# Causal mask added by VectorE, head outputs stored by query tile, and out-of-range slots left to the gather's bound

**Profiler page.** How to read it: one execution, slowest core, us unless ns; L and a number is a source line. 1 busy time by engine, 2 the same in 40 slices (tenths; PEclk the granted TensorE clock), 3 DMA queues, 4 the chain that set the end, 5 groups by cost and what they waited for, 6 DMA issues and landing times. The chain is left out here.

```text
span 2056.7 us, 35458 instructions
## 1 busy us (share of the span) xinstructions
PE 1920.3 (93%) x10338; PEld 1594.2 (78%) x10338; DVE 1463.7 (71%) x2588; ACT 1142.9 (56%) x2414; POOL 680.1 (33%) x523
## 2 busy tenths in 40 slices
PE   4999999969999999999999999999997999978998
PEld 2678878758888878888788788888886888866776
DVE  6767777447777767777777777787776667637664
ACT  1345544246666656666566666666665777742111
POOL 1047711062111422110611115212104676647642
PEclk9999999979999999999999999999998999999999
DMA  5233322131121111221212211111215899978995
GB/s 205 95 118 121 119 101 100 62 118 53 50 75 42 57 43 50 65 69 36 59 42 66 64 42 56 47 49 33 88 42 174 296 313 309 308 224 270 274 236 158
DMA packets 145269, 243.09 MB, mean 118 GB/s; under 512 B 27106, under 2 KB 68194, under 8 KB 140644
## 3 DMA queue, kind: packets, MB, share of 16 engines
q1 hardware_dynamic: 94288, 141.41, 21.3%
q10 hardware_dynamic: 35988, 62.11, 9.6%
q0 software_dynamic: 14848, 37.81, 6.5%
HBM read 173.96 MB, written 67.31 MB: 117 GB/s over the span
## 5 line engine op out<-in xcount | busy, mean ns | idle before, releaser
L835 ACT ACTIVATE pt_hi<-p_tr 128x512 fp32r<-128x512 f32 (+3 forms) x640 | 341.7, 534 | 316.4 <-PE p_tr L976 307.3
L905 DVE TENSOR_TENSOR pt_lo<-p_tr,pt_hi 128x512 fp32r<-128x512 f32 (+3 forms) x640 | 389.7, 609 | 156.6 <-ACT pt_hi L835 151.6
L821 ACT ACTIVATE prob<-p_s,neg_max 128x512 f32<-128x512 f32 (+3 forms) x640 | 396.9, 621 | 70.3 <-DVE neg_max L898 31.4
L893 DVE TENSOR_REDUCE chunk_max<-p_s 128x1 f32<-128x512 f32 (+2 forms) x576 | 357.6, 621 | 69.0 <-PE p_s L956 62.0
L976 PE MATMUL p_tr<-cst,prob 128*128 128x128 f32 x2176 | 345.7, 274 | 6.5 <-issue 6.2
L976 PEld LDWEIGHTS p_tr<-cst,prob 128*128 128x128 f32 x2176 | 269.2, 141 | 67.3 <-issue 7.4
L73 PE MATMUL p_o<-pt_hi,v_hi 128*128 128x512 f32 (+3 forms) x640 | 285.4, 446 | 30.6 <-DVE head_out L923 28.3
L750 POOL TENSOR_TENSOR q_hi<-pair_raw,cst 128x512 fp32r<-128x512 f32 x64 | 82.5, 1288 | 680.6 <-PE p_s L956 606.3
L951 PE MATMUL p_s<-k_hi,q_hi 128*128 128x512 f32 (+3 forms) x640 | 239.5, 374 | 17.8 <-POOL k_lo L753 14.0
L955 PE MATMUL p_s<-k_lo,q_hi 128*128 128x512 f32 (+3 forms) x640 | 245.6, 384 | 0.0
L956 PE MATMUL p_s<-k_hi,q_lo 128*128 128x512 f32 (+3 forms) x640 | 236.8, 370 | 0.0
(11 more groups left out here) (203 smaller groups left out, 3808.0 us busy)
## 6 DMA issues: line engine op xcount, KB each, us to landing
pair_raw<-in_wgu SPq DMA_DIRECT2D x32, 1024.0 KB, 8.1
qk_heads<-t SPq DMA_DIRECT2D x80, 256.0 KB, 2.9
pair_raw<-qk_heads SPq DMA_DIRECT2D x80, 256.0 KB, 3.3
inv_cols<-inverse_sums ACTq DMA_DIRECT2D x64, 256.0 KB, 3.2
o_heads<-head_out ACTq DMA_DIRECT2D x64, 256.0 KB, 2.4
pair_raw<-o_heads SPq DMA_DIRECT2D x16, 1024.0 KB, 11.1
dn_raw<-in_wdn ACTq DMA_DIRECT2D x30, 512.0 KB, 5.9
expert_rows<-rows_out ACTq DMA_DIRECT2D x32, 384.0 KB, 4.1
```

What stands on the lines that cost most here:

```text
L821: nc.scalar.activation(prob[:, m % HU, 0:w], p_s[:, m % SRING, 0:w], ACT.Exp, bias=neg_max[:, row % NRING:row % NRING + 1], accum_out=chun ...
L835: nc.scalar.activation(pt_hi[:, m % PRING, x:TG], p_t[:, m % TRING, x:TG], ACT.Copy)\
L893: v.tensor_reduce(chunk_max[:, row % NRING, c:c + 1], s, AX.X, ALU.max).then_inc(max_chain, 1)
L905: v.tensor_tensor(pt_lo[:, m % PRING, x:TG], p_t[:, m % TRING, x:TG], pt_hi[:, m % PRING, x:TG].bitcast(F32), ALU.subtract).then_inc(pt_re ...
```

**Timings so far.**

| what | value |
| --- | --- |
| time, median of three (lowest to highest) | 2065.48 us (2059.22 to 2068.67) |
| the profiled execution's own time, and its span | 2058.47 us, 2056.7 us |
| TensorE busy, its weight loads busy | 1920.3 us (93%), 1594.2 us (78%) |
| VectorE, ScalarE, GpSimd busy | 1463.7 us (71%), 1142.9 us (56%), 680.1 us (33%) |
| loads of head outputs in `combine`: number, size, median from issue to landing | 16, 1024 KB, 11.1 us |
| stores of head outputs in `attend` | 64, 256 KB, 2.4 us |
| gathers of expert rows in `combine`: number, mean on GpSimd | 96, 1271 ns |
| bytes moved | 243.09 MB, mean 118 GB/s |

**Computes.**

```python
xn = _layernorm(x)
...
scores = jnp.einsum('bgjtd,bjsd->bgjts', q, k) * scale
scores = jnp.where(mask[None, None, None], scores, -jnp.inf)
wei = jax.nn.softmax(scores, axis=-1)
out = jnp.einsum('bgjts,bjsd->bgjtd', wei, v)
s = out.transpose(0, 3, 1, 2, 4).reshape(B, T, H * HD) @ Wo + bo
...
valid = pos < CAP
...
w_slot = jnp.where(valid, topk_w.reshape(-1), 0.0)
y = yb[eid, pos] * w_slot[:, None]
routed = y.reshape(-1, K, Hd).sum(axis=1)
...
x = x + s * _silu(routed + shared)
```

**Patch.** The queries are scaled by a negative factor, so that row maxima become minima and the exponential takes scale -1. The mask product is gone from TensorE; on the diagonal chunk one VectorE instruction adds +1e30 in place in PSUM and takes the minimum, instead of the plain reduction. The head outputs lie in memory as tile, row, head, query, so that a tile's load reads 8 KB in one piece for each partition (512 bytes before), and a store writes pieces of 512 bytes (2 KB before). Slots of assignments beyond the capacity stay out of range, where they were set to row 0 before, and the gather skips them; both buffers are zeroed once ahead of the gathers.

```diff
-QSCALE = HEADS ** -0.5
+QSCALE = -HEADS ** -0.5
...
-            link(v.tensor_tensor(dk[:, :, :], dk[:, :, :], held, ALU.mult))
             link(v.tensor_copy(keep["slot"][:, :, :], dk[:, :, :]))
...
-                                         bias=neg_max[:, row % NRING:row % NRING + 1],
+                                         bias=row_min[:, row % NRING:row % NRING + 1], scale=-1.0,
...
-                    nc.scalar.dma_start(d["o"][bass.ds(KV * g + j, 1), :, r * TG:(r + 1) * TG].rearrange("a p n -> p a n"),
-                                        head_out[:, n % 2:n % 2 + 1, :]).then_inc(out_stored[n % 2], 16)
+                    nc.scalar.dma_start(d["o"][4 * r:4 * r + 4, :, bass.ds(KV * g + j, 1), :].rearrange("i p a q -> p i (a q)"),
+                                        head_out[:, n % 2, :].rearrange("p (i q) -> p i q", i=4)).then_inc(out_stored[n % 2], 16)
...
+                    if c < r:
+                        v.tensor_reduce(part, s, AX.X, ALU.min).then_inc(min_chain, 1)
+                        return
+                    masked = lambda into, floor: v.tensor_tensor_reduce(s, s, mask[:, TG - width(r, i, c):TG], 1.0, floor,
+                                                                        ALU.add, ALU.min, into)
                     if r == 0:
-                        v.tensor_reduce(nm, s, AX.X, ALU.max, negate=True).then_inc(max_ready, 1)
+                        dve.sem_inc(diagonal_seen, 1)
+                        masked(least, 3e38).then_inc(min_ready, 1)
                         return
-                    v.tensor_reduce(chunk_max[:, row % NRING, c:c + 1], s, AX.X, ALU.max).then_inc(max_chain, 1)
-                    if c == r:
-
-                        made = (HU - UNITS[0]) * (4 * j + g) + BEFORE[r] - UNITS[0] + (i + 1) * (r + 1)
-                        dve.wait_ge(max_chain, made)
-                        v.tensor_reduce(nm, chunk_max[:, row % NRING, 0:r + 1], AX.X, ALU.max, negate=True).then_inc(max_ready, 1)
+
+                    made = (HU - 2 * UNITS[0]) * (4 * j + g) + sum(4 * n + (n > 1) * 4 for n in range(1, r)) + i * (r + (r > 1))
+                    dve.wait_ge(min_chain, made + r)
+                    dve.sem_inc(diagonal_seen, 1)
+                    if r == 1:
+                        masked(least, chunk_min[:, row % NRING, 0:1]).then_inc(min_ready, 1)
+                        return
+                    masked(part, 3e38).then_inc(min_chain, 1)
+                    dve.wait_ge(min_chain, made + r + 1)
+                    v.tensor_reduce(least, chunk_min[:, row % NRING, 0:r + 1], AX.X, ALU.min).then_inc(min_ready, 1)
...
                     nc.tensor.matmul(out, q_hi[:, a], k_hi[:, keys], start=True, stop=False)
-                    if c == r:
-
-                        nc.tensor.matmul(p_s[:, m % SRING, w - P:w], ident_r[:, :], mask_r[:, :], start=False, stop=False)
...
-                sp.dma_start(o_raw[:, b, :, :], d["o"].rearrange("h p n -> p h n")[:, :, bass.ds(t * P, P)]).then_inc(o_loaded[b], 16)
+                sp.dma_start(o_raw[:, b, :, :], d["o"][bass.ds(t, 1)].rearrange("a p h n -> p (a h) n")).then_inc(o_loaded[b], 16)
...
+            pool.wait_ge(cleared, 2)
             with pool.Fori(0, NT // 2) as i:
...
+            for b in range(2):
+                v.memset(chosen[:, b, :, :], 0.0).then_inc(cleared, 1)
             next_slots(0, 0)
...
-        "o": nc.dram_tensor("o_heads", (HEADS, P, T), F32).ap(),
+        "o": nc.dram_tensor("o_heads", (NT, P, HEADS, P), F32).ap(),
```

More of the change, by code:

```diff
@@ L53, in constant_table @@
     t[:, C_ID:C_ID + P] = np.eye(P)
-    t[:, C_MASK:C_MASK + P] = np.triu(np.full((P, P), -1e30), 1)
+    t[:, C_MASK:C_MASK + P] = np.triu(np.full((P, P), 1e30), 1)
     t[:, C_UPPER:C_UPPER + P] = np.triu(np.ones((P, P)), 1)
@@ L639, in attend @@
         pt_hi, pt_lo = sb("pt_hi", [P, PRING, TG], F32R), sb("pt_lo", [P, PRING, TG], F32R)
-        chunk_max, neg_max = sb("chunk_max", [P, NRING, 4]), sb("neg_max", [P, NRING])
+        chunk_min, row_min = sb("chunk_min", [P, NRING, 4]), sb("row_min", [P, NRING])
         chunk_sum, row_sum = sb("chunk_sum", [P, NG, 4, NG]), sb("row_sum", [P, NG, 4])
@@ L644, in attend @@
         head_out = sb("head_out", [P, 2, TG])
-        ident_r, mask_r = sb("ident_r", [P, P], F32R), sb("mask_r", [P, P], F32R)
+        mask = sb("mask", [P, TG])
         cst = keep["cst"]
@@ L648, in attend @@
         p_s, p_t, p_o = ps("p_s", [P, SRING, 512]), ps("p_tr", [P, TRING, 512]), ps("p_o", [P, 512])
-        const_ready = sem("const_ready")
+        mask_ready, diagonal_seen = sem("mask_ready"), sem("diagonal_seen")
         q_loaded = [sem(f"q_loaded{r}") for r in range(NG)]
@@ L655, in attend @@
         q_split, k_split, v_split = sem("q_split"), sem("k_split"), sem("v_split")
-        scores_ready, max_chain, max_ready, exp_done = sem("scores_ready"), sem("max_chain"), sem("max_ready"), sem("exp_done")
+        scores_ready, min_chain, min_ready, exp_done = sem("scores_ready"), sem("min_chain"), sem("min_ready"), sem("exp_done")
         bank_filled, pt_hi_ready, pt_ready = sem("bank_filled"), sem("pt_hi_ready"), sem("pt_ready")
@@ L819, in exp @@
                     if c == 0:
-                        act.wait_ge(max_ready, 64 * j + row + 1)
+                        act.wait_ge(min_ready, 64 * j + row + 1)
                     nc.scalar.activation(prob[:, m % HU, 0:w], p_s[:, m % SRING, 0:w], ACT.Exp,
-                                         bias=neg_max[:, row % NRING:row % NRING + 1],
+                                         bias=row_min[:, row % NRING:row % NRING + 1], scale=-1.0,
                                          accum_out=chunk_sum[:, r, i, c:c + 1]).then_inc(exp_done, 1)
@@ L878, in _ @@
             v = nc.vector
-            v.tensor_copy(mask_r[:, :], cst[:, C_MASK:C_MASK + P]).then_inc(const_ready, 1)
-            v.tensor_copy(ident_r[:, :], ident).then_inc(const_ready, 1)
+            v.memset(mask[:, 0:TG - P], 0.0).then_inc(mask_ready, 1)
+            v.tensor_copy(mask[:, TG - P:TG], cst[:, C_MASK:C_MASK + P]).then_inc(mask_ready, 1)
+            dve.wait_ge(mask_ready, 2)
             dve.sem_inc(out_ready, 2)
@@ L888, in chunk @@
                     s = p_s[:, m % SRING, 0:width(r, i, c)]
-                    nm = neg_max[:, row % NRING:row % NRING + 1]
+                    least = row_min[:, row % NRING:row % NRING + 1]
+                    part = chunk_min[:, row % NRING, c:c + 1]
+                    if c < r:
[3 more added lines that the diff above has]
+                                                                        ALU.add, ALU.min, into)
                     if r == 0:
-                        v.tensor_reduce(nm, s, AX.X, ALU.max, negate=True).then_inc(max_ready, 1)
+                        dve.sem_inc(diagonal_seen, 1)
+                        masked(least, 3e38).then_inc(min_ready, 1)
                         return
-                    v.tensor_reduce(chunk_max[:, row % NRING, c:c + 1], s, AX.X, ALU.max).then_inc(max_chain, 1)
-                    if c == r:
-                        made = (HU - UNITS[0]) * (4 * j + g) + BEFORE[r] - UNITS[0] + (i + 1) * (r + 1)
-                        dve.wait_ge(max_chain, made)
-                        v.tensor_reduce(nm, chunk_max[:, row % NRING, 0:r + 1], AX.X, ALU.max, negate=True).then_inc(max_ready, 1)
+                    made = (HU - 2 * UNITS[0]) * (4 * j + g) + sum(4 * n + (n > 1) * 4 for n in range(1, r)) + i * (r + (r > 1))
[7 more added lines that the diff above has]
+                    v.tensor_reduce(least, chunk_min[:, row % NRING, 0:r + 1], AX.X, ALU.min).then_inc(min_ready, 1)
                 def unit(g, r, k):
@@ L934, in _ @@
         def _(pe):
-            pe.wait_ge(const_ready, 2)
             pe.sem_inc(scores_ready, SCORE_CREDIT)
@@ L1062, in _ @@
                 sp.wait_ge(gu_ready, E + b + 1)
-                sp.dma_start(o_raw[:, b, :, :], d["o"].rearrange("h p n -> p h n")[:, :, b * P:(b + 1) * P]).then_inc(ahead_loaded, 16)
+                sp.dma_start(o_raw[:, b, :, :], d["o"][b]).then_inc(ahead_loaded, 16)
             sp.wait_ge(x_psum, E + CR)
@@ L1306, in combine @@
         weight_ready, slot_ready, turned = sem("weight_ready"), sem("slot_ready"), sem("turned_c")
+        cleared = sem("chosen_cleared")
         o_hi_ready, o_ready, s_done = sem("o_hi_ready"), sem("o_ready"), sem("s_done")
```

**Predicted.** The prediction took TensorE to limit attention (483 of 500 us busy) and, after the change, combine. Its terms, 24 + 19 - 3 = 40 us less, gave 2025 us, with a range of 2004 to 2048 us.

**After the run.** Change in run time: -1.6%.

The changed kernel takes 2029.53 us, median of 4 runs (2027.96 to 2031.48). Runs of the kernel before beside it took 2063.58 us. The ratio is 0.9835, with a 95% interval of 0.9809 to 0.9861: 34 us less. The profiled execution after has a span of 2028.5 us, 28.2 less than the one before.

A forecast was written before the change was run, and what follows sets the result against it.

The forecast's parts named there:

- 24 us for attention: Attention: taking 256 mask products off TensorE saves 24 us, counted from 28 because some may return as waits.
- 19 us for the last stage: Combine, the last stage: with TensorE as the limit, 15 tiles take 177 us instead of 196, 19 us less.
- 3 us lost to the zeroing: Last stage: zeroing the two buffers delays the first gathers by some 3 us.
- A mask product is worth 0.11 us of TensorE: Attention: the next product starts 0.11 us after the mask product, so 256 of them are worth 28 us.
- 24 of the 28 us arrive: Attention: of 28 us of mask products, 24 us are counted as gain, as some may return as waits.
- The masked minimum costs VectorE no more than the reduction: Attention, VectorE: no extra time expected; a two-input subtraction with full output takes 690 ns at 512 columns, the reduction 689.
- In the last stage TensorE becomes the limit: Combine: TensorE stops waiting for head loads and limits at about 11.8 us a tile, 19 us less over 15 tiles.
- The 196 us that the forecast read from two stretches: Combine before the change: 15 tiles in stretches of 90 and 106 us, at 12.1 and 13.9 us a tile.
- The change halves the gathered rows and makes the load contiguous: Combine: half of a tile's 1.5 MB of gathered rows goes and its 1 MB head load becomes contiguous.
- Zeroing the two buffers delays the first gathers by 3 us: Start of the last stage: zeroing both buffers holds back the first gathers by some 3 us.

**Why the prediction was right, and where its steps were not.**

The kernel became faster for two reasons. Attention, which TensorE limits, fell from 1120.9 to 1101.6 us, as 256 mask products left TensorE. The last stage's time from the first product with Wo to the end fell from 216.7 to 202.4 us, as TensorE no longer waits for head outputs: ScalarE, which splits them for TensorE, waited 47.5 us for their loads before and waits 0.8 us after. Of the gain 4.5 us went back into the zeroing of two buffers. With `project` 1.0 less and `experts` 1.9 more, the sum is 28 us by the traces. The medians give 34 us; the traced execution of the kernel before was 5 us under that kernel's median and that of the kernel after 1 us over its own, and no trace shows where these 6 us lie.

The forecast was 40 us less, at 2025 us; 2029.53 us was measured. Its three terms are right in kind, and each was set some 2 to 5 us too favourably: 24 us for attention against 19.3, 19 us for the last stage against 14.3, 3 us lost to the zeroing against 4.5. That the total came within 5 us of the forecast owes something to luck, as the four runs of the kernel before beside the result lay high: their median is 2063.58 us, and 13 later runs of the same kernel had 2054.84, another 13 had 2051.68. With every gather moving all its rows again and the rest as changed, which leaves the stage times as they are, the kernel took 2030.42 us, 24 us under the first 13.

- **A mask product is worth 0.11 us of TensorE, the distance to the next start, and not its record of 0.27.** Right. The chunk of scores that has the mask became 0.10 to 0.12 us shorter at its four widths (128 to 512 columns), which is 28 us over 256. The Trainium skill says in "Trainium Kernel Development and Optimization", Performance Expectations, that matmul busy time is a bad metric for how close a kernel is to roofline because matmuls are pipelined; the trace agrees that records overlap, 0.27 us a record against 0.11 us from start to start.
- **24 of the 28 us arrive, as some may return as waits.** About right in size. With no mask anywhere attention took 1095.7 us, against 1117.6 us in one trace with the mask product and 1120.9 us in another: 21.9 to 25.2 us arrive. The main return is the wait of TensorE for VectorE to empty the one PSUM bank of attention outputs, 25.3 us in the first of these traces with the product and 32.8 us without.
- **The masked minimum costs VectorE no more than the reduction.** This step failed. The fused instruction takes 696 ns against 690, or 759 where it also reads its start value. A read of its accumulator follows each of the 256; it takes 142 ns, of which some 83 overlap the end of the instruction before. The Trainium skill has this in "VectorE: DVE Perf Modes", Two Vector instructions with no wait between them: an operation that also writes out its accumulator is two instructions; the trace agrees. Attention with the masked minimum took 1101.7 and 1102.0 us in the same group of runs as 1095.7 us without any mask. So about 6 us are lost, though VectorE was busy for only 863.7 us of the 1101.6; that the read, and not the rest of VectorE's new work on the diagonal, causes them is not shown. The move from TensorE to VectorE is worth 16 us in this group, and 19 us between the two traces of the result.
- **In the last stage TensorE becomes the limit, at 11.8 us a tile, and this saves 19 us over 15 tiles.** The mechanism was right: from the third tile on, tiles now start 11.75 us apart (1859.99, 1871.74, 1883.48). The size was off: 14.3 us. Before, the third to the tenth tile already started 11.75 us apart, and 13.7 of the 14.3 us come from the six distances behind them, of 13.1 to 14.9 us, where TensorE waited. The 196 us that the forecast read from two stretches also held 6 us that no faster load removes: the second tile takes 13.8 us after the change, not 11.75, and the last takes 15.8 us to the end of the kernel, as its products are followed by its mixing.
- **The change halves the gathered rows and makes the load contiguous.** Both were given as the reason; either is enough. With only the heads stored by head again this stretch took 203.9 us, with only the slots back in range 202.5 us, and with both back 220.5 us. Once either part is there, the other bought 1.5 us at most. From the fourth tile on, a tile was late only where its load took 14.5 us or more, in all eight traces, so a load that lands still sooner brings nothing.
- **Zeroing the two buffers delays the first gathers by 3 us.** Right in kind, mis-sized and misplaced: it was 4.5 us, and it delayed VectorE's split of the first heads, not only the gathers. Without the zeroing the first product with Wo came 8.3 us after the experts' end instead of 12.8.

**What to carry to other kernels.**

Cost a matmul by the distance between starts, and then ask what TensorE meets when it arrives earlier: here, as 28 us of products left, its wait for a single PSUM bank grew by 7.5 us. Two parts that relieve the same wait do not add up; undo each alone and both together before either gets the credit. A fused instruction that returns a scalar per row can bring a second instruction with it, so look for it in the trace before counting the fusion as free. Times of single kernels that differ by a few us need the stage times of their traces beside them.

**What the runs showed of the hardware that was not expected.**

- The piece size of the head loads mattered less than what shared the DMA engines with them. With halved gathers the 1 MB loads landed in 6.6 us in 512-byte pieces and 5.7 us in 8 KB pieces; with full gathers in 12.7 or 11.3 us (two kernels) in 512-byte pieces and 8.0 or 9.2 us (two kernels) in 8 KB pieces.
- A gather whose rows are half out of range takes GpSimd as long as a full one: 1271 ns on average before, 1328 ns after. Its bytes do fall: the software queue moved 37.81 MB before and 25.26 MB after.
- In the last stage a wait costs TensorE twice. After the 6.5 us pause ahead of the second tile in the kernel after, the granted clock was 0.50 for the next 4.4 us, the level of 1.2 GHz, and products of 512 columns followed each other at 0.43 us. Later in the same tile it was 1.00, the level of 2.4 GHz, and they followed at 0.23 us. Over the last 120 us the granted clock was 0.94 in the kernel before and 0.93 in the one with only the masked minimum, whose TensorE waits for heads, and 1.00 in the changed kernel and in both that undo one part of it for the last stage.
